# A decoder of 32 short sequences: the issue order of its five engines is replaced

## What was changed

The five strings of `ORDER` are replaced by others of the same length in which each letter occurs as often as before. No instruction is added, removed or altered; what differs is how the steps of the four streams are interleaved on TensorE, VectorE, ScalarE, GpSimd and SyncE. Within one stream the steps keep their order. The diff for VectorE and ScalarE is of the same kind as that for TensorE, and of these two it is left out but for the last line of VectorE's.

```diff
 ORDER = {
     "PE": (
-        "ABCDBBACACBAADCBDBABACAADBACCBBDCDCADDCDBDAAABCAABCBAADCBBACBADBCABCDCDBCABDDCACDDBAADCADBAADBCACBAC"
-        "DCBDCBDBABDCACBCACDBBABDCCBCADCADCBDACBABDCADBCAADBCCABCDABADBDCDDADDBAAAAAADBCBCBBBBBDABCACDCCDCCCD"
-        "BAADBADDDADDACACBBABBAABCBDCBDBCABACCACCADCCABADBDBBDAABDBCDDCDDBACCADCBACDBDCBADCBDDCACBADDAACDBBDA"
-        "DCBACBADCCACBDBCADCBDBCADCBABCDADBDBAACDABCADBCDBADABCCADCACBDBDABABDCCADCBABCADABDAACBABDCBBDBCBDAD"
-        "ACCDCCBDABACDCADDDDABABCACAAABBBBBBDCDCBACAACACCCCDCDBADBABDBDCAADDBDDCBACACABDCCDBDBDCCBADBDCACADDB"
-        "ACDBDADBCBCCDAABACBACBDBCDBAACDCADBBCBADDBDCAADCACBBDADCBDAABADCCBADCDBCBADCACBACDABCABDAAAABCBDBCBD"
-        "BDBABACDDCDCCCCABBACADDADDAADDCACBAABBBBBBDCBDCACABACADCCCCCDBAADBABDBCDDDDADABBCACCBBDACBDCDDCBACBD"
-        "DCACBDAADCADBDAABDACBCCBACDCBBDAABCDDCBCDABCADBDBDCCBAADACBBACDDBAADBACCDCABCBDDBDCABACDCACABDADBAAA"
-        "CABDCBDBCBBBDACCBCADCDCCDDDDDDBBCCDD"),
+        "ABCADAACBBDCBAADCBACBAACDBABBBDDCCCADDCADDABABCAABCBADCABBACBADBCABCDCDBACBDDCADDCACBADABAABDCDACABC"
+        "DCBDCBABDBCDACBCADCABBBCDBCCADACDCDABCBABCDDABACDABACCBDBACADBDDCDABAADADABADACCBDBBBBCBBAACCDCCCDCD"
+        "ABABDADDADDDBCCAABABBBABACDCBDCABBAACACCCCCDABDABDBDBADCDBBDADACDCCBADCACDBDBDBCCABDDCACBADDACADBBDD"
+        "CAABCBDACCACBBDCABDCDBCADCABDCABDBACDABDABCABDCDBAADCBCADCBACBBDDAABACDCDABACBADCDABAACDBBBDBBCBCADA"
+        "DDCCDCCBBACADCDADDADBAACABCAABBBBBBCDCDACBAACACCCCCDABDADBDBBADDADCDDBCBACABBCDCCDABDDCBACDBDCACBDAC"
+        "DADBBDABCDCACABDACBACBDBACDABCDCADBBCBADDCBDACADBACABDDCBDAABACCDABBDCDCABDACBACDCBACBADAAAABDCBDBBB"
+        "CDABBCADCDCCCCCDBABADADDDADAADBCACAABBBBBCDBDCBACABACACDCCCCDABADBABBDACDDADDDCBBACBCBDCACDBDDCBCABD"
+        "DCACDABADCADBDAABDACBCCBACDBCBDBACACDDBCDABCDBADCBDCBAADACBBACDDBAADBCCADCABBCDDBDCABACDCACBADDBDAAA"
+        "AACBCDBCBBBBACDBCACDCDCDCDDDDBDBCCDD"),
 ...
     "POOL": (
-        "ABACDBABCCDDABCDABACBADBCCADDAAABABBBCCCABDAACDCDBADBBADACBCCBDBDCDCACDBDDCADBACBADCCDBADAAABABBBCCC"
-        "BCDAADADCBDABDBABACBCCDBDCDACCDBDDCADBAACBDCDCABDAAABBABBCBCCACAADCDDBDABBADABCCCBBDCDADCCDDDBCADBAC"
-        "BDCBADACABDACBCBAAACDDBADBBCCCDBDDCD"),
+        "ABACDABCBCDDABCDABACABDCCADDBAAABBBABCCCABAADCDCDBABDBADCABCCBDBCDDCACDBDDCADABCABDCBCDADAAABABBBCCB"
+        "CCDAAADDCBDABDBABACBCCDBDCADCCDBDDCADBACBAADCDCBDAAABBBABCCCBACDAADDCBDABBADABCCCBBDCDADCCDDBDCADBAC"
+        "BDCDABAABCACBCBADAADCDBDABBCCCDBDDCD"),
     "SP": (
-        "ABCDAACBBDCDAACDBBCDABAABACCDBCDDBCDABACBCABDDCDBACD"),
+        "ABCDAABCBAACDBDCDBCDAAABBABCDCDDCBCDAABCABDCBCDDABCD"),
 }
 ...
 # last line of "DVE"
-        "ADCCABDABDCBABDDACBAACCDBADBBCADDCACBDBDCBCDDCAAACDAAABBDABDCCABBCBACBDDCCDBDDDBCDCDCD"),
+        "DACCBADABDCBABDDACABACDCBDABCBADDCABCDCBDBCDCADACDAADAABABDBCABCBCABDBCDDCCBDDDBCDCDCD"),
```

More of the change, by code:

```diff
@@ L1402 @@
-        "ACDBDADBCBCCDAABACBACBDBCDBAACDCADBBCBADDBDCAADCACBBDADCBDAABADCCBADCDBCBADCACBACDABCABDAAAABCBDBCBD"
-        "BDBABACDDCDCCCCABBACADDADDAADDCACBAABBBBBBDCBDCACABACADCCCCCDBAADBABDBCDDDDADABBCACCBBDACBDCDDCBACBD"
-        "DCACBDAADCADBDAABDACBCCBACDCBBDAABCDDCBCDABCADBDBDCCBAADACBBACDDBAADBACCDCABCBDDBDCABACDCACABDADBAAA"
-        "CABDCBDBCBBBDACCBCADCDCCDDDDDDBBCCDD"),
-    "DVE": (
[L1407 to L1413, removed]
-        "ADCCABDABDCBABDDACBAACCDBADBBCADDCACBDBDCBCDDCAAACDAAABBDABDCCABBCBACBDDCCDBDDDBCDCDCD"),
@@ L1415 @@
-    "ACT": (
[L1416 to L1423, removed]
+        "ABCADAACBBDCBAADCBACBAACDBABBBDDCCCADDCADDABABCAABCBADCABBACBADBCABCDCDBACBDDCADDCACBADABAABDCDACABC"
@@ new lines @@
+        "CDABBCADCDCCCCCDBABADADDDADAADBCACAABBBBBCDBDCBACABACACDCCCCDABADBABBDACDDADDDCBBACBCBDCACDBDDCBCABD"
+        "DCACDABADCADBDAABDACBCCBACDBCBDBACACDDBCDABCDBADCBDCBAADACBBACDDBAADBCCADCABBCDDBDCABACDCACBADDBDAAA"
+        "AACBCDBCBBBBACDBCACDCDCDCDDDDBDBCCDD"),
+    "DVE": (
+        "ABBCCDCDADAABBACCABADABBCDADBCACADCBDDBCCBAACDAADBAABDCAABABBCBBBABCCDCDCCCBDDDCDADDADAACABADCBABBCC"
+        "CABDBCABDCABCDACBBDBCACDACDBCDADBCAABCBADBCCAADABCDBCDBDBDDAAADCCDAAADABBBADBDBBCCACBACCBCDDBAADCBDD"
+        "CDACDABBCBADAADABABCBDCACCBCBACBACDADACBDABCABDABDDCABDDCBDABBCDBCCDCCCBDCDADDDADCADABDBACABBCACABCD"
+        "BCDBCBADDCCAAABDBDABBCDADCABADCBCADBBCAADCADBCBCDBBADCADDACCCDBBAAABDDADBBABCCAADCBBDBCCDCBACDDAACDA"
+        "CDAABBBCDABADACBBCCDBCAABCCBADDCADBBAACAADCDDBABCDBDBCDBBCABCCDCDCCBDCDADDDDCADBAADBCABABCAACBCBDBCA"
+        "DBCADBDCCBADABDABDDCACAABDCBCADBABADDCABCDCBCBDBCACDAADCCAAABDBBDAADBBDBCCACCABBDBCDCDABADACCDDACAAC"
+        "BDBBDABDAADBCCBCCAABCBCBAADCDABCDABAACADDDBBBDCDCBDBBACBCCDCDCCBDCDDADDADAACDBADABCBBCABCCADBACDBCDB"
+        "DACCBADABDCBABDDACABACDCBDABCBADDCABCDCBDBCDCADACDAADAABABDBCABCBCABDBCDDCCBDDDBCDCDCD"),
@@ new lines @@
+    "ACT": (
+        "AAABCBACBDBACACBDAACDBBCBDACCDDBDAADCBDAABCCABDABADCCBAABBBACBDDCACCDBACADDDCBABDAABCDBACCDACDBBDBCA"
+        "ACDCBBDBCACCDADABCBCDBCDAADACBBBACCAADDDAABBDAAADADCBCBCBAABBCBCBDACDCBCBDACDADADBADAACDBCDBBCADABDB"
+        "CABBCBBCCADCAADCAACBCDCBDDBCDACBDADDBDBACCADADBCDBDBCACBCDACBDADACDBDBACBDAACDCCDBBCBACDADCABBDCBDDA"
+        "CCAABBDBDDAACCACBBABDDAACDACABABACBADBDCABCBDCBAABDBCDCDACDBBACDCDACBADBAADDCCABAACBDADBBBCBBBACDCAC"
+        "CCAACDCABCBDDDCDDBABDACDBADCADBCBADBCDBCDCACBDACDBADCBDABDCDACBCADABCDBCBADAACCDBBBDDCCDAAACBBBDDDAA"
+        "ACCBBADCBDDACAABCCABADBAABCABDCDBABBBACCADCDCDBCCDABCADBADAADBDCACDAAABCBDBCDBBBACBBDCACCDACACDCCDBA"
+        "BDDCABDBCADDADBACBDCBDBACDDBCADCBCACDABCDBADDAABDCACBCDCBBDBACACDACDBDBDCBDCAAACBBDDBAADCACCBBDBDDCA"
+        "CCAABADADABDACABBCACBABCBBDCACCDDCDBBDDDDACCBDDCBDCD"),
```

## The computation

```python
x = _layernorm(x + _L0_attn_ref(x, w_qkv, w_conv1))      # agent attention, softmaxes over whole batches
x = _layernorm(x + _L0_xattn_ref(x, ctx, ctx, cell_mask, seq_mask, W_k, b_k, W_o, b_o))
#   softmax(x (ctx W_k^T + b_k)^T + log(cell_mask) + log(seq_mask)) ctx W_o^T + b_o
x = _layernorm(x + _L0_ffn_ref(x, Wg, Wq, Wk, Wv, Wo))   # 50 tokens with the highest gate, 16 heads of 16
x = _layernorm(x + _L1_attn_ref(x, Wq, bq, Wk, bk, Wv, bv, Wo, bo))   # 16 heads, band of 64 tokens to each side
x = _layernorm(x + _L1_xattn_ref(x, ctx, ctx, Wq, bq, Wk, bk, Wv, bv, Wo, bo))
x = _layernorm(x + _L1_ffn_ref(x, w_int8, weight_scale, bias))        # rms norm, 8-bit rounding, 256x256
```

## Where the time went without the edit

| | before |
|---|---|
| time, median of 3 | 867.41 us |
| profiled execution, its own time | 868.22 us |
| span of that execution | 866.2 us |
| TensorE matmul busy | 786.6 us (91%), 7995 instructions |
| VectorE busy | 655.1 us (76%), 1973 |
| ScalarE busy | 491.0 us (57%), 1509 |
| GpSimd busy | 361.4 us (42%), 604 |
| chain that ended last, by engine | PE 42%, DVE 12%, POOL 8%, ACT 4%, issue 2% |

### Profiler output for the unedited kernel

How to read it: one execution, slowest core, us unless ns; L and a number is a source line. 1 busy time by engine, 2 the same in 40 slices (tenths; PEclk the granted TensorE clock), 3 DMA queues, 4 the chain that set the end, 5 groups by cost and what they waited for, 6 DMA issues and landing times.

```text
span 866.2 us, 20713 instructions
## 1 busy us (share of the span) xinstructions
PE 786.6 (91%) x7995; PEld 605.1 (70%) x7995; DVE 655.1 (76%) x1973; ACT 491.0 (57%) x1509; POOL 361.4 (42%) x604
## 2 busy tenths in 40 slices
PE   7888999998898898999989899999988899999993
PEld 5556777766676677766766778876767688877771
DVE  5245698687786778779677889889678789889676
ACT  3016345585655543577656564578656564588654
POOL 0259313204776522401776642311776632202654
PEclk8779999999999999999999999999999999999996
DMA  7792000001324200000153300000152300000001
GB/s 222 222 337 107 2 3 1 2 3 31 132 94 176 75 1 2 2 2 7 54 193 127 119 10 3 1 3 14 48 192 93 128 9 2 2 2 2 2 1 38
DMA packets 22994, 53.31 MB, mean 62 GB/s; under 512 B 3808, under 2 KB 9600, under 8 KB 22896
## 3 DMA queue, kind: packets, MB, share of 16 engines
q1 hardware_dynamic: 22896, 51.99, 18.2%
HBM read 48.67 MB, written 3.31 MB: 60 GB/s over the span
## 4 chain that ended last, share of the span: by engine, by line
PE 42%; DVE 12%; POOL 8%; ACT 4%; issue 2%; DMA 1%; DVEq 0%; ACTq 0%; POOLq 0%; SPq 0%
PE psum L436 8%; PE psum L441 7%; PE psum L478 5%; PE psum L621 3%; PE psum L464 3%; PE psum L643 3%; PE psum L634 3%; POOL rstd L1195 2%; ACT x L701 2%; DVE bn L937 1%; POOL xplus L1202 1%; PE psum L539 1%; PE psum L556 1%; PE psum L565 1%; POOL work L1206 1%
## 5 line engine op out<-in xcount | busy, mean ns | idle before, releaser
L701 ACT ACTIVATE x<-res,ez,rstd 100x256 f32<-100x256 f32 x160 | 87.5, 597 | 59.7 <-POOL ez L1198 59.6
L478 PE MATMUL psum<-eT,ctx 128*128 128x100 f32 x768 | 95.5, 280 | 2.1 <-DVE eT L961 1.2
L1193 POOL TENSOR_SCALAR ve<-mv 100x2 f32<-100x2 f32 x96 | 22.5, 234 | 179.2 <-DVE mv L940 175.4
L478 PEld LDWEIGHTS psum<-eT,ctx 128*128 128x128 f32 x768 | 92.0, 196 | 4.6 <-DVE eT L961 2.5
L695 ACT ACTIVATE eT<-psum 100x400 f32<-100x400 f32 (+3 forms) x128 | 62.6, 495 | 45.8 <-PE psum L471 14.3
L464 PE MATMUL psum<-ctxT,qT 128*100 128x361 f32 x256 | 85.4, 477 | 2.1 <-ACT qT L717 1.0
L805 ACT ACTIVATE work<-psum,mx 100x100 f32<-100x100 f32 x256 | 67.7, 364 | 22.4 <-DVE mx L1104 22.2
L1177 POOL TENSOR_TENSOR kT<-cell,kT 100x722 f32<-100x722 f32 x12 | 20.6, 1718 | 134.1 <-ACT cell L675 134.1
L695 ACT ACTIVATE xT<-psum 128x400 f32<-128x400 f32 (+2 forms) x80 | 35.7, 446 | 69.8 <-PE psum L580 27.7
L1195 POOL TENSOR_TENSOR rstd<-ve,minus_half 100x2 f32<-100x2 f32 x96 | 69.7, 726 | 8.0
L811 ACT ACTIVATE work<-psum,mx 100x100 f32<-100x100 f32 x256 | 68.4, 386 | 6.1 <-DVE mx L1107 6.1
(11 more groups left out here) (241 smaller groups left out, 2020.5 us busy)
## 6 DMA issues: line engine op xcount, KB each, us to landing
ctx<-in_ctx SPq DMA_DIRECT2D x16, 768.0 KB, 7.5
ctxT<-in_ctxT SPq DMA_DIRECT2D x16, 722.0 KB, 6.0
cell<-in_cell SPq DMA_DIRECT2D x12, 282.0 KB
seq<-in_seq SPq DMA_DIRECT2D x12, 282.0 KB
x<-in_x SPq DMA_DIRECT2D x16, 200.0 KB
out<-vs SPq DMA_DIRECT2D x16, 200.0 KB
eT<-agent_rows SPq DMA_DIRECT2D x12, 200.0 KB
work<-in_x SPq DMA_DIRECT2D x4, 400.0 KB
```

The lines of the kernel that those rows point to most:

```text
L478: last = e.matmul(bk[b][:, c * S:(c + 1) * S], s.ctx[:, b, j, c * P:(c + 1) * P], s.pT[:, b, j, :], start=j == 0, stop=j == S2C - 1)
L701: e.activation(dst[0:S, b, :], s.res[0:S, b, :], ACT.Identity, scale=s.rstd[:, b:b + 1], bias=s.shift[:, b:b + 1]).then_inc(*act.up(f"x{b}"))
```

## On the chip

The edit cost 1.3% of the run time.

The kernel with the new strings takes 879.96 us (median, 877.84 to 883.13) beside 867.82 us for the kernel before on the same chip: ratio 1.0132, 95% interval 1.0091 to 1.0173. In a second session the same kernel gave 878.82 us beside 869.92 us, ratio 1.0113 (1.0047 to 1.018).

The account below looks back on a forecast made before the run. TensorE was taken to bound the kernel from the end of the agent part to about 830 us, its work unchanged. Recovered idle time gave 867.4 - 3.4 = 864 us, with a range of 852 to 874 us.

Parts of the forecast that it names:

- TensorE bounds the kernel, and its work stays: From the end of the agent part to about 830 us TensorE is the bound; its 786.6 us of matmuls stay.
- The new strings recover a tenth of the 33.6 us of idle time in the stretches of cross attention: TensorE idle in 200 to 300, 400 to 500 and 600 to 700 us: finer mixing of streams saves some 3.4 us.
- the wait for the exponentials: Cross attention: transposes of exponentials wait for ScalarE, TensorE's largest wait, 14.9 us in 19 waits; another stream's matmuls could fill it.
- From the third turn on the strings are close, so little happens there: From the third turn on the new strings are close to the old, so only about a tenth is recovered.
- The tail is left alone: Last 37 us, 17.0 us TensorE idle: VectorE and GpSimd chain of C and D, strings end alike; no gain expected.
- The strongest way to the other side: Swapped neighbours put dependent steps together on TensorE: ten more unhidden waits of 0.8 us, 875 us; slower by over 0.3%: 0.30.

## Looking back

### Why the prediction was wrong

The prediction was 864 us with a range of 852 to 874 us; the kernel took 880 us. **The main cause of the slowdown is where single steps stand in the new strings: TensorE comes to them before their data is there, idles some 4 us more, and its clock is at half rate more often.** With 12 letters of the new order moved by at most four places, and nothing else changed, the kernel took 872.5 us instead of 878.8 us, against 869.9 us for the kernel before; 17 of the 23 pairs of steps that this turned round then stood as in the old order. Its mean granted clock was 0.975, as that of the kernel before, where the 15 runs of the kernel after have 0.968.

- *TensorE bounds the kernel, and its work stays.* The bound was right. That its busy time would stay at 786.6 us was wrong: it rose to 792.1 us with the same 7995 matmuls, because in the middle of the run 30.7 us instead of 13.7 us passed at the half-rate clock. From 62 us to 26 us before the end the sum is 12 us = 4.0 us of idle time + 8.5 us of half-rate clock (an upper estimate) - 0.5 us of rest. In a second profile of the same kernel it is 4.4 + 5.1 + 2.5; most of that rest comes from ahead of the strings, as TensorE left the agent part at 56.7 us there and at 55.1 us in the kernel before. Counted from the end of the agent part the sums are 12.6 = 4.0 + 8.7 - 0.1 and 10.9 = 4.4 + 5.6 + 0.9. The sum of the prediction had no term for the clock, although the windows it was read from show 0.98 and 0.97 in two of the three stretches with the waits.
- *The new strings recover a tenth of the 33.6 us of idle time in the stretches of cross attention.* This is the step that failed. Those stretches have 34.2 us after the change, and the wait for the exponentials went from 14.9 to 16.3 us. The tenth came from no row: it was argued from the look of the strings, letters that alternate where six of one stream stood together. But alternation says nothing by itself: six letters in a row can be six short steps whose data is ready, and one letter of another stream two places too early holds up everything behind it on its engine. What decides is the time between a step and the step on another engine that feeds it, and that is not in the string.
- *From the third turn on the strings are close, so little happens there.* Wrong as well. They are not much closer: behind letter 424 of TensorE's string a step stands 0.7 places away from its old place on average, and 1.0 ahead of it. With the old order kept until 480 us and the new one behind it the kernel was 0.34% slower (interval -0.04% to 0.71%), and the profile puts 3 us between 480 and 812 us. With the new order in the first 165 us alone it was 0.55% slower (0.22% to 0.87%), with the new order behind 165 us alone 0.39%. The cost adds up from small pieces, each of a size that its interval hardly fixes.
- *The tail is left alone.* Right: its idle time is 16.1 us where it was 17.0 us.
- *The strongest way to the other side, ten more waits of 0.8 us, 875 us.* Nearer in time, but not what happened: TensorE had 83 waits instead of 82 and 4.0 us more idle time instead of 8. The clock came on top, for which this way had no term either: it priced a wait at its own length. The wait for the picked tokens at 110.7 us grew from 1.01 to 1.89 us; 7 us at half rate followed it, in which eight passes of a projection took 2.08 instead of 1.16 us.

The Trainium skill, page "TensorE: Matmul & The Clock Gate", section "What's actually happening", says that a clock gate lets through fewer pulses depending on how busy the array has been lately. The trace agrees in kind: 1.11 us of work in 3 us, and then a granted clock of 0.51. The page "Perfetto Trace Analysis" of the Trainium skill, section "Identifying the Most-Contended Engine", says that the matmul busy share is no good measure of how close a kernel is to its limit, as pipelined instructions look smaller in a trace. Here it misled for another reason: busy time rose by 5.5 us for the same matmuls, at a lower clock.

What stays open: how much of the average 10 to 12 us is clock and how much idle time. The mean clock of the runs of the kernel after is 0.004 to 0.008 lower than that of the kernel before, which is 3 to 7 us of a span of 870 us if all of it lay in the middle of the run; the share of the clock in the two profiles is 8.5 and 5.1 us. The first of these is from an execution with a low clock (0.962, second lowest of eleven). Runs of equal mean clock point to a smaller share: at 0.974 and 0.975 the kernel after took 876.5 to 879.2 us (four runs), at 0.974 to 0.976 the kernel before 870.8 us (median of eight), so that some 6 us of the difference are left; the mean clock takes in the agent part and the tail, so this is an estimate. It is more than the 4.0 us of idle time, and what makes up the remainder is not shown. That the waits bring the falls about is argued from where they stand: in the middle of the run the kernels before and after both have 12 waits of over 1 us, but the clock fell to half rate four times in one and six times in the other. With the new order up to 480 us and the old one behind it, a profiled execution had the waits of 1.89 and 1.92 us and still only 10.2 us at half rate. A run that keeps the waits and hinders the falls was not made. It is also not shown which of the 12 letters matter most, nor where the 2.6 us come from that they leave (interval 0 to 5.6 us).

### What to carry to other kernels

In a kernel whose engines execute interleaved streams in a fixed order, a new order is not judged by how finely it mixes: lay the measured durations behind each other with their waits, or look in the trace for the steps that TensorE reaches before their data. Laid out so at the full clock, the steps gave 11 us for the new order (10 to 12 measured) and 9 us back for the 12 moved letters (6 measured): good enough to find places that cost time, not to price them. Allow for more than its length when a wait of TensorE is long, since a fall of the clock may follow it, as it did behind six of the 12 waits of over 1 us in one profile of the new order and four in the other; at the place at 251 us the same idle time, cut into waits of at most 1.24 us, was not followed by a fall in the one execution profiled. A few letters can make most of the difference between two orders: 12 of 2,662 gave back 6 of 9 us.

### What was not expected

- The waits of one order repeat almost exactly in two executions (1.89 and 1.89, 1.93 and 1.92, 2.26 and 2.25 us), while the falls of the clock behind them do not. The times of one order scatter: the 13 runs of the kernel before in the last session went from 863.5 to 874.9 us. Part of that may lie ahead of the strings: TensorE left the agent part, which is the same in all kernels here, between 52 and 58 us in the eight profiled executions.
- The strings of the engines depend on each other: by the semaphore waits of the kernel, the new string of TensorE, VectorE or ScalarE alone, beside the old ones of the others, has steps that wait for each other in a circle. GpSimd's or SyncE's alone has not, but no run exchanged one of these, so the cost is not put down to one engine.
- The clock also fell right behind a wait of only 1.31 us, at 203 us, ahead of which 64 matmul passes had been running; in the second profile the same wait had no fall. The timeline of the kernel after there, and of the kernel with 12 letters moved with the same eight passes at the full clock:

```profile
203.02 0.75 PE L634 MATMUL psum<-ident,work 100*100 100x100 f32 x4 [1.31 <-ACT work L805]
203.56 3.41 PE L441 MATMUL psum<-a_o,aT 128*100 128x256 f32 x8
```

```profile
199.01 1.97 PE L441 MATMUL psum<-a_o,aT 128*100 128x256 f32 x8 [0.71 <-DVE aT L1116]
```

The passes take 3.41 us instead of 1.97 us.
